# Column numbers of the one-hot operations read from PSUM, and one PSUM bank for the dense sums

### What is the reference?

```python
src_h = h[src] @ W_msg.T + b_msg
msg = src_h + edge_embed[clip(edge_type, 0, 8)]
messages = segment_sum(msg, dst, num_segments=12500)
h_new = gru_cell(messages, h, W_ih, W_hh, b_ih, b_hh)
out = layernorm(h + h_new)
```

### Which lines change?

The counted columns are copied once into a PSUM bank (`table_bank`), and every one-hot comparison on VectorE's path of the main part reads them there. The bank is taken from `psf`, which goes from two banks to one; so block q's first product waits for the copy of block q-1. In the order of work, the S, T and C of a block come at 2%, 6% and 10% of the next block, whose F items begin at 17%. The split of the features at the start rotates over three banks in place of four.

```diff
+XB = 3
-TURNED = (4, 9, 16)
+SETTLED = (0.02, 0.06, 0.10)
+CLEAR = 0.17
...
+        free = CLEAR if late else 0.0
         mixed = sorted([((k + 0.5) / len(own), u) for k, u in enumerate(own)] +
-                       [((k + 0.5) / PARTS, u) for k, u in enumerate(parts)])
+                       [(free + (1 - free) * (k + 0.5) / PARTS, u) for k, u in enumerate(parts)] +
+                       [(at, u) for at, (_, u) in zip(SETTLED, late)])
...
-        psf = pb("psf", [P, 2, 512])
+        psf = pb("psf", [P, 512])
+        table_bank = pb("table_bank", [P, 512])
-        xbank = [pAB[:, 0, :], pAB[:, 1, :], psf[:, 0, :], psf[:, 1, :]]
+        xbank = [pAB[:, 0, :], pAB[:, 1, :], psf[:, :]]
+        numbers_words = table_bank[:, 0:MOST * HC // 2]
+        count_up = numbers_words.bitcast(F16)
...
+            more(v.tensor_copy(numbers_words, iota[:, :].bitcast(F32)))
...
                         v.tensor_tensor(onehots(g)[0], rel[:, g, :].unsqueeze(2).to_broadcast([P, G, w]),
-                                        iota[:, 0:w].unsqueeze(1).to_broadcast([P, G, w]), ALU.is_equal)
+                                        count_up[:, 0:w].unsqueeze(1).to_broadcast([P, G, w]), ALU.is_equal)
...
-                        numbers = iota[:, 0:m * HC].rearrange("p (d c) -> p d c", c=HC)
+                        numbers = count_up[:, 0:m * HC].rearrange("p (d c) -> p d c", c=HC)
...
-                            iota[:, 0:P].rearrange("p (c t) -> p c t", t=2).unsqueeze(1).to_broadcast([P, k, P // 2, 2]),
+                            count_up[:, 0:P].rearrange("p (c t) -> p c t", t=2).unsqueeze(1).to_broadcast([P, k, P // 2, 2]),
...
-                    if t >= 4:
-                        pe.wait_ge(S["s_xl"], t - 3)
+                    if t >= XB:
+                        pe.wait_ge(S["s_xl"], t - XB + 1)
...
-                            elif q >= 2:
-                                pe.wait_ge(S["s_cp"], q - 1)
+                            else:
+                                pe.wait_ge(S["s_cp"], q)
...
-                            pe.matmul(psf[:, q % 2, 0:3 * H], Bb[q % 2][0:kk, HT + h, :],
+                            pe.matmul(psf[:, 0:3 * H], Bb[q % 2][0:kk, HT + h, :],
```

More of the change, by code:

```diff
@@ L150, in dense_units @@
         pe = sum(0.03 + 0.045 * DS[u[1]][1] for u in own) + 0.35 * len(parts)
+        free = CLEAR if late else 0.0
         mixed = sorted([((k + 0.5) / len(own), u) for k, u in enumerate(own)] +
-                       [((k + 0.5) / PARTS, u) for k, u in enumerate(parts)])
+                       [(free + (1 - free) * (k + 0.5) / PARTS, u) for k, u in enumerate(parts)] +
+                       [(at, u) for at, (_, u) in zip(SETTLED, late)])
         span = max(dve / 0.67, pe / 0.70)
-        spots = (0,) + TURNED + (len(mixed),)
-        for k in range(4):
-            units += [(span / len(mixed), u) for _, u in mixed[spots[k]:spots[k + 1]]] + late[k:k + 1]
+        last = 0.0
+        for at, u in mixed:
+            units.append((span * (at - last), u))
+            last = at
         late = []
@@ L574, in _ @@
             more(v.memset(psg[:, :], 0.0))
+            v.wait_ge(S["s_io"], 1)
+            more(v.tensor_copy(numbers_words, iota[:, :].bitcast(F32)))
             v.wait_ge(S["s_dc"], 16)
@@ L668, in _ @@
             dense_keys(2)
-            v.wait_ge(S["s_io"], 1)
             v.wait_ge(S["s_z"], 8)
@@ L756, in prepare @@
                         v.tensor_tensor(onehots(g)[0], rel[:, g, :].unsqueeze(2).to_broadcast([P, G, w]),
-                                        iota[:, 0:w].unsqueeze(1).to_broadcast([P, G, w]), ALU.is_equal)
+                                        count_up[:, 0:w].unsqueeze(1).to_broadcast([P, G, w]), ALU.is_equal)
                         v.tensor_tensor(tohb[:, b, 0:G * ND2].rearrange("p (g u t) -> p g u t", u=2, t=NT),
                                         typ[:, g * G:g * G + G].unsqueeze(2).unsqueeze(3).to_broadcast([P, G, 2, NT]),
-                                        iota[:, 0:NT].unsqueeze(1).unsqueeze(1).to_broadcast([P, G, 2, NT]),
+                                        count_up[:, 0:NT].unsqueeze(1).unsqueeze(1).to_broadcast([P, G, 2, NT]),
                                         ALU.is_equal).then_inc(S["s_oh"], 1)
@@ L818, in consume @@
                             v.wait_ge(S["s_tt"], q)
-                        v.tensor_reduce(added[:, :], psf[:, q % 2, 0:3 * H].rearrange("p (c f) -> p f c", c=3), AX, ALU.add
+                        v.tensor_reduce(added[:, :], psf[:, 0:3 * H].rearrange("p (c f) -> p f c", c=3), AX, ALU.add
                                         ).then_inc(S["s_sc"], 1)
@@ L880, in split @@
                     pe.wait_ge(s_xd[t % 4], 16 * (t // 4 + 1) + (16 if h1 == HI else 0))
-                    if t >= 4:
-                        pe.wait_ge(S["s_xl"], t - 3)
-                    pe.matmul(xbank[t % 4][:, 0:m], ident[:, :], x1[:, t % 4, 0:m], start=True, stop=True,
+                    if t >= XB:
+                        pe.wait_ge(S["s_xl"], t - XB + 1)
+                    pe.matmul(xbank[t % XB][:, 0:m], ident[:, :], x1[:, t % 4, 0:m], start=True, stop=True,
                               skip_group_check=True)
                     pe.wait_ge(S["s_xc"], t + 1)
-                    pe.matmul(xbank[t % 4][:, 0:m], nid[:, :], xs[:, h0:h1, 0, :], start=False,
+                    pe.matmul(xbank[t % XB][:, 0:m], nid[:, :], xs[:, h0:h1, 0, :], start=False,
                               stop=True, skip_group_check=True).then_inc(S["s_p1"], 1)
@@ L891, in split @@
                     pe.wait_ge(S["s_xe"], t)
-                    pe.matmul(xbank[(t - 1) % 4][:, 0:m], nid[:, :], xs[:, h0:h1, 1, :], start=False,
+                    pe.matmul(xbank[(t - 1) % XB][:, 0:m], nid[:, :], xs[:, h0:h1, 1, :], start=False,
                               stop=True, skip_group_check=True).then_inc(S["s_p2"], 1)
@@ L1013, in _ @@
                             for t in range(NT):
-                                ins = pe.matmul(psf[:, q % 2, 3 * H:3 * H + FB], sel[:, NT - 1 - t:NT - 1 - t + P], Bb[q % 2][:, t, :], start=False,
+                                ins = pe.matmul(psf[:, 3 * H:3 * H + FB], sel[:, NT - 1 - t:NT - 1 - t + P], Bb[q % 2][:, t, :], start=False,
                                                 stop=(t == NT - 1), skip_group_check=True)
@@ L1019, in _ @@
                         pe.wait_ge(S["s_sc"], q + 1)
-                        pe.matmul(psf[:, q % 2, 0:FB], added[:, :], ident[:, :], start=True, stop=True, skip_group_check=True
+                        pe.matmul(psf[:, 0:FB], added[:, :], ident[:, :], start=True, stop=True, skip_group_check=True
                                   ).then_inc(S["s_tt"], 1)
@@ L1062, in split @@
                         act.wait_ge(S[ready], t - back + 1)
-                        act.copy(xs[:, h0:h1, c, :], xbank[(t - back) % 4][:, 0:(h1 - h0) * H]
+                        act.copy(xs[:, h0:h1, c, :], xbank[(t - back) % XB][:, 0:(h1 - h0) * H]
                                  .rearrange("p (h f) -> p h f", f=H)).then_inc(S[done], 1)
@@ L1126, in _ @@
                             act.wait_ge(S["s_pm"], POS[q // 2 - 1] + 1)
-                        act.copy(cnts[0:ND2, 0, o:o + FB], psf[0:ND2, q % 2, 3 * H:3 * H + FB])
-                        act.copy(den[:, o:o + FB], psf[:, q % 2, 0:FB]).then_inc(S["s_cp"], 1)
+                        act.copy(cnts[0:ND2, 0, o:o + FB], psf[0:ND2, 3 * H:3 * H + FB])
+                        act.copy(den[:, o:o + FB], psf[:, 0:FB]).then_inc(S["s_cp"], 1)
                     elif it[0] in STAGES:
```

### What did one profiled run look like?

How to read it: one execution, slowest core, us unless ns; L and a number is a source line. 1 busy time by engine, 2 the same in 40 slices (tenths; PEclk the granted TensorE clock), 3 DMA queues, 4 the chain that set the end, 5 groups by cost and what they waited for, 6 DMA issues and landing times.

```text
span 1118.8 us, 23055 instructions
## 1 busy us (share of the span) xinstructions
PE 971.3 (87%) x8257; PEld 632.9 (57%) x8257; DVE 834.0 (75%) x2678; ACT 636.1 (57%) x1217; POOL 845.7 (76%) x811
## 2 busy tenths in 40 slices
PE   5667888887997898889989989999999999999983
PEld 2246555554555555556656655666666666666652
DVE  8736677676786787678867778778878887887554
ACT  4653243663573466566746667566666666665633
POOL 7757777777777777777777777777777777777772
PEclk9975899999999999999999999999999999999997
DMA  8886123333332333333334333333333333333342
GB/s 259 229 272 214 50 62 89 88 86 85 88 96 77 87 101 88 89 95 92 88 82 107 84 89 100 90 89 94 100 82 103 89 98 95 102 98 85 100 115 60
DMA packets 95858, 117.37 MB, mean 105 GB/s; under 512 B 20091, under 2 KB 81399, under 8 KB 95736
## 3 DMA queue, kind: packets, MB, share of 16 engines
q0 software_dynamic: 36800, 76.33, 25.7%
q1 hardware_dynamic: 57080, 37.80, 11.6%
q10 hardware_dynamic: 1856, 1.68, 0.5%
HBM read 99.74 MB, written 16.00 MB: 103 GB/s over the span
## 4 chain that ended last, share of the span: by engine, by line
PE 47%; POOL 17%; DMA 12%; issue 8%; ACT 8%; DVE 6%; ACTq 0%; POOLq 0%; DVEq 0%
PE psf L1009 21%; POOL xg L521 17%; DMA xg<-x_split,idx 10%; PE psb L995 8%; PE pAB L952 4%; PE psg L977 4%; PE pAB L938 4%; ACT mem L1118 4%; PE pAB L955 2%; PE psg L973 1%; PE psg L982 1%; DVE ohk L580 1%; DVE ohk L776 1%; ACT L1105 1%; DMA xg<-in_x,idx 1%
## 5 line engine op out<-in xcount | busy, mean ns | idle before, releaser
L521 POOL DMA_INDIRECT xg<-x_split,idx x680 | 723.1, 1063 | 207.3 <-issue 178.6
L1009 PE MATMUL psf<-mem 128*128 128x384 bf16 x2548 | 569.8, 330 | 15.0 <-ACT mem L1118 15.0
L1118 ACT CAST mem<-psb 128x432 f16<-128x432 f32 x832 | 399.2, 524 | 315.9 <-PE psb L995 313.0
L995 PE MATMUL psb<-ohk,ohl 128*128 128x108 bf16 (+3 forms) x1801 | 386.6, 259 | 16.3 <-ACT mem L1118 11.5
L776 DVE TENSOR_TENSOR ohk<-iota,prm 128x392 bf16<-128x392 f16 (+3 forms) x842 | 311.6, 411 | 70.3 <-PE psb L995 68.3
L1009 PEld LDWEIGHTS psf<-mem 128*128 128x128 f16 x2548 | 215.1, 98 | 105.7 <-ACT mem L1118 21.7
L995 PEld LDWEIGHTS psb<-ohk,ohl 128*128 128x128 bf16 x1801 | 172.9, 99 | 152.8 <-ACT mem L1118 28.6
L784 DVE TENSOR_TENSOR ohl<-iota,prm 128x512 bf16<-128x512 f16 x421 | 175.9, 418 | 0.0
L807 DVE TENSOR_TENSOR mem<-mem,psg 128x112 f32 (+10 forms) x192 | 56.9, 296 | 138.8 <-PE psg L982 120.6
L977 PE MATMUL psg<-ohs,xg 128*128 128x56 bf16 (+9 forms) x2040 | 109.4, 196 | 57.3 <-DMA xg<-x_split,idx 52.9
L977 PEld LDWEIGHTS psg<-ohs,xg 128*128 128x128 bf16 x2040 | 91.0, 97 | 83.4 <-DMA xg<-x_split,idx 62.7
(11 more groups left out here) (126 smaller groups left out, 750.9 us busy)
## 6 DMA issues: line engine op xcount, KB each, us to landing
xg<-x_split,idx POOLq DMA_INDIRECT x680
x_split<-mem SPq DMA_DIRECT2D x24, 384.0 KB
xb<-in_xT SPq DMA_DIRECT2D x49, 128.0 KB
arena<-in_xN SPq DMA_DIRECT2D x49, 128.0 KB
arena<-in_x SPq DMA_DIRECT2D x24, 256.0 KB, 5.9
out<-spill SPq DMA_DIRECT2D x18, 128.0 KB
out<-arena SPq DMA_DIRECT2D x17, 128.0 KB
out<-arena SPq DMA_DIRECT2D x112, 8.0 KB
```

What stands on the lines that cost most here:

```text
L521: pool.indirect_dma_start(out=xg[:, p % RING, :] if split else xg32(p % RING), out_offset=None, in_=x_d if split else x, in_offset=bass.In ...
L995: ins = pe.matmul(psb[:, bank % NB, held * HC:(held + m) * HC], ohl[:, e % KB, :], ohk[:, e % KB, d * HC:(d + m) * HC], start=(k == 0), st ...
L1009: pe.matmul(psf[:, q % 2, 0:3 * H], Bb[q % 2][0:kk, HT + h, :], xs[0:kk, h, :, :].rearrange("p c f -> p (c f)"), start=(h == 0), stop=(h = ...
L1118: act.copy(Bb[q % 2][:, :, n:n + MOST], psb[:, bank % NB, 0:MOST * HC].rearrange("p (d h) -> p h d", h=HC)).then_inc(S["s_eb"], 1)
```

### How long did it take before?

| | |
|---|---|
| profiled execution, time / span | 1120.88 us / 1118.8 us |
| busy: TensorE (PE), VectorE (DVE), ScalarE (ACT), GpSimd (POOL) | 971.3, 834.0, 636.1, 845.7 us |
| mean granted TensorE clock | 0.959 of full speed |
| 150 to 1060 us: PE busy, DVE busy | 826.3 us, 706.1 us of 910 us |
| DVE, all `ohk` one-hots (line 776) | 311.6 us in 842 instructions |
| DVE, all `ohl` one-hots (line 784) | 175.9 us in 421 instructions |
| chain that ended last, by engine | PE 47%, POOL 17%, DMA 12%, issue 8%, ACT 8%, DVE 6% |

### What happened to the run time?

The kernel now needs 4.9% less time.

The kernel takes 1063.49 us after the change (median of 10 runs, 1061.01 to 1067.48) against 1117.69 us before: a ratio of 0.9512, interval 0.9492 to 0.9533, so 54.2 us less. The profiled execution has a span of 1064.9 us (1118.8 us before).

The account below looks back on a forecast made before the run. TensorE was taken to cap the gain at its 52.9 us of gather waits. The sum was 1117.65 - 53 + 12 (waits that stay or turn) + 5 (single bank) + 2 (split) = about 1084 us, range 1062 to 1116 us.

Parts of the forecast that it names:

- The mechanism: In the long middle part, GpSimd's gathers are held while VectorE reads two SBUF operands; counted columns in PSUM leave one.
- GpSimd's saving: If all 680 gathers of the middle part fall to 0.95 us, GpSimd saves 77 us.
- 10 to 15 us of the 52.9 us of gather waits: Part of TensorE's middle-part gather waits expected to stay or become waits for evictions and one-hots, as VectorE is busy.
- the 41 us of the sum: TensorE's gather waits in the forecast sum: 53 us taken off, 12 us added back for waits that stay or turn.
- its work stays, so at most the 52.9 us of gather waits go: Cap on the gain: TensorE's work is unchanged, so only its 52.9 us of waits for gathers can go.
- costs of 3 to 8 us for the single bank: With one bank for the sums, TensorE waits at some of 25 block changes, 0.1 to 0.3 us each, a guess.
- 1 to 3 us for the split at the start: Three banks in the split at the start may add 1 to 3 us.
- The strongest way to the other side: PSUM operand doubles VectorE's 0.52 ns per element in comparisons, adding about 304 us; time about 1220 us; chance 15%.

### Why was the prediction right?

The forecast was 1084 us, with a range of 1062 to 1116 us, and faster; 1063.5 us was measured. The mechanism was right. The size was not: the gain is 54 us where 34 us were forecast, so the time lies 1.5 us inside the lower end of the range.

**The main cause is that GpSimd is no longer held.** Before, one of the 680 gathers took 1.063 us in the mean and up to 3.63 us beside VectorE's comparisons with two SBUF inputs; after, 0.950 us and at most 1.19 us. With the changed order and single bank kept, and only the column numbers put back in SBUF, the gathers took 1.057 us and the kernel 1118.17 us (0.9985 of the time before, 0.9957 to 1.0012). In the kernel after, the place of that operand is worth 54.7 us, the whole difference within the noise. The Trainium skill, "SBUF — State Buffer", section "SBUF: two separate sides", describes an exclusive lock on a port pair, for the whole of an instruction, between VectorE with two SBUF inputs and a GpSimd operation that reads SBUF. The traces agree. A gather reads its row numbers from SBUF; before the change 210 gathers started while a two-input comparison had 0.2 us or more left, and 176 of them ended 0.81 to 0.83 us after the end of that comparison. After the change 221 gathers met a comparison with as much left, and they took 0.946 us in the mean. So long comparisons hold most: with only the `ohk` comparisons back on two SBUF inputs (312 us in all, up to 0.97 us each) the mean gather was 70 ns longer, with only the others (304 us, up to 0.52 us each) 29 ns.

**That GpSimd's saving is larger than the gain, because TensorE is the next limit: right in its mechanism.** GpSimd saved 77 us, as forecast; the span fell by 53.9 us, and the chain that ended last went from 47% to 64% TensorE. GpSimd in turn waited 64.0 us for TensorE to free gather buffers, 40.7 us before. The forecast let 10 to 15 us of the 52.9 us of gather waits stay or turn into others. 14.6 us stayed, so 38.3 us went, near the 41 us of the sum; a further 2.9 us went from the waits for the first 88 gathers (9.4 to 6.5 us), which the sum left out.

**The step that was mis-sized is "its work stays, so at most the 52.9 us of gather waits go".** The gain passed that cap. In the profile TensorE's busy time fell too, from 971.3 to 956.9 us. These 14.4 us and the 41.2 us of gather waits, less 1.7 us by which TensorE's other idle time grew (85.2 to 86.9 us), make the fall of 53.9 us. Of the 14.4 us, 9.3 us lie in the matmuls that consume the gathers (109.4 to 100.1 us busy) although one such matmul takes 196 ns in both, and 5.5 us in the products with the feature parts (569.8 to 564.3 us). My reading is that matmuls whose data are all there overlap in time more than those that wait for their buffers one after the other. That was not tested by itself, but with the numbers back in SBUF the first group is at 110.5 us.

**The costs of 3 to 8 us for the single bank and 1 to 3 us for the split at the start were too high, or paid for by the new order.** The single bank did bring waits, 13.0 us for the copy and 7.0 us for the transpose, but the old order had 15.0 us, for evictions, and 2.5 us at the same two places: 2.5 us more, net. And with the numbers in SBUF the order, the bank and the split together cost nothing that can be measured (1118.17 us, 0.9957 to 1.0012 of the time before). The split did wait longer for its loads (16.0 us in place of 11.7 us). Still the first gather from the split features started at 164.7 to 170.3 us in five kernels with three banks in the split, and at 164.3 to 168.1 us in three with four, so no cost shows there.

**The strongest way to the other side, a comparison at half speed with an operand in PSUM, did not come.** 1,568 elements took 965 ns before and 962 ns after, 392 took 350 and 348 ns: 0.52 ns per element both times. The Trainium skill, "VectorE: DVE Perf Modes", has two statements on it. Its perf-mode tier table gives `tensor_tensor` with any PSUM operand half the rate of 16-bit data in SBUF; this trace disagrees for fp16 numbers in PSUM with a 16-bit output. Its section "Why PSUM operands drop a tier" allows the faster rate, and the trace agrees with that.

**Open: how much the new order adds once the operand is in PSUM.** The operand with the old order and three banks of count matrices was not tried: it needs nine PSUM banks, and the kernel has eight. With two banks for the count matrices the operand alone moved the time from 1138.25 to 1120.35 us, and the order with the single bank from there to 1106.25 us. So the order may have a part in the 54 us after the operand has freed the gathers; by itself it has none.

### What carries over to other kernels?

When GpSimd issues gathers without a pause, compare the longest with the median gather and look what VectorE runs beside the long ones: here one operand of VectorE's comparisons moved to PSUM took the mean gather from 1.063 to 0.950 us, and VectorE paid nothing for it. If only some of the operands can move, those of the longest instructions come first: with the `ohk` comparisons back on SBUF, up to 0.97 us each, the kernel lost 28.8 us, with the others, with about as much busy time but at most 0.52 us each, 9.0 us, with all of them 54.7 us. Where the bank comes from matters as much as the move. Taken from the sums, with an order of work to suit, the change gained 54 us. Taken from the eviction banks, with the old order, it gained nothing over the kernel before, since TensorE waited 55 us for evictions in place of gathers.

### What did the runs show of the hardware that was not expected?

- A gather's hold goes by what is left of one instruction, not by VectorE's busy time. A gather that starts beside a comparison with two SBUF inputs ends 0.82 us after that comparison's end, or takes its 0.946 us, whichever is later: 336 of 379 such gathers before the change are within 0.015 us of that. The median gather (0.946 to 0.950 us) hardly moved in any run, since before the change 371 of the 680 met no such comparison or only the last 0.13 us of one. The long ones weigh most: 91 gathers took over 1.2 us, and they carry 58 of the 80 us by which all were held.
- TensorE's recorded busy time went along with how its operands arrived: the same 2,040 matmuls of 195 to 196 ns were 109.4 us busy when they waited 52.9 us for gathers and 100.1 us with 14.6 us of waits. With the numbers in PSUM and two banks for the count matrices, where 0.8 us of such waits was left, it was 96.0 us, and the kernels between lie in the same order (106.3 us with 33.9 us, 101.9 us with 20.0 us, 98.5 us with 10.3 us).
